# A quarter of each weight tensor's low half made on GpSimd instead of VectorE, in a graph layer followed by a mixture of experts

### What is the reference?

```python
mask = (adj > 0)                      # adj: 2048 x 2048 int32
agg = mask @ layernorm(x) / maximum(deg, 1)
h0 = relu(concat(xn @ W_self + b_self, agg @ W_nb + b_nb) @ W_comb + b_comb)
x = x + h0
# then, on layernorm(x): B=1, S=2048, H=256, I=1024, E=8 experts, K=2
gate_probs = softmax(x @ gate_w + gate_b)
top_v, top_i = top_k(gate_probs, K)
top_w = softmax(top_v)
for e in range(E):
    ce = sum(where(top_i == e, top_w, 0))
    h = relu(x @ w1[e] + b1[e])
    ye = h @ w2[e] + b2[e]
    out = out + ce * ye
```

### What was edited?

In the row-tile stage, the second piece of a tensor's low half is cut from 1024 to 512 columns on VectorE. The other 512 columns, the last quarter of the tensor, are made by GpSimd in two instructions: the raw quarter is multiplied by the scale in place, then the high half is subtracted from it. GpSimd does this after `rows_low` and before `dispatch`. `weight_high` waits for this quarter of the tensor before, and so do the engines at the start of the expert stage. The three tensors split in the projection stage are as before.

```diff
@@ block.gpsimd, in the row-tile stage
+            def weight_low(w):
+                hi, lo = wsplit(w)
+                blk, at = quarter_of(w, 3)
+                pool.wait_ge(s_whi, 2 * w + 2)
+
+                raw = raw_w(w)[:, blk, at]
+                pool.tensor_scalar(raw, raw, w_scale[:, w:w + 1].bitcast(F32), None, ALU.mult).then_inc(s_wls, 1)
+                pool.wait_ge(s_wls, w - EARLY + 1)
+                pool.tensor_tensor(lo[:, blk, at], raw, hi[:, blk, at], ALU.subtract).then_inc(s_wlq, 1)
+
...
                 if s >= 2:
                     rows_low(s - 2)
+                if s + EARLY < NT:
+                    weight_low(s + EARLY)
                 for t in SENT.get(s, ()):
                     dispatch(t)
@@ new helper
+        def quarter_of(w, i):
+
+            if w % 2 == 0:
+                return slice(i // 2, i // 2 + 1), slice(i % 2 * I // 2, (i % 2 + 1) * I // 2)
+            return slice(i * KI // 4, (i + 1) * KI // 4), slice(0, D)
@@ block.scalar, weight_high(w)
                 wait(act, s_wlo, w)
+                wait(act, s_wlq, w - EARLY)
                 act.activation(half_of(hi, w, half), half_of(raw_w(w), w, half), ACT.Copy,
@@ block.vector
-            def low_part(w, i):
+            def low_part(w, i, quarter=False):
...
-                ins = dve.scalar_tensor_tensor(out=lo[:, blk], in0=raw_w(w)[:, blk],
+                at = slice(0, width)
+                if quarter:
+
+                    blk, at = quarter_of(w, 2)
+                ins = dve.scalar_tensor_tensor(out=lo[:, blk, at], in0=raw_w(w)[:, blk, at],
                                                scalar=w_scale[:, w:w + 1].bitcast(F32),
-                                               in1=hi[:, blk], op0=ALU.mult, op1=ALU.subtract)
+                                               in1=hi[:, blk, at], op0=ALU.mult, op1=ALU.subtract)
...
                 if low is not None:
-                    low_part(low, 1)
+                    low_part(low, 1, quarter=True)
@@ SyncE, ScalarE and TensorE, before the expert stage
                 wait for s_wlo to reach NT
+                wait for s_wlq to reach NT - EARLY
```

More of the change, by code:

```diff
@@ L253, in gnn_moe_kernel @@
             sem(n) for n in ("s_rt", "s_shift", "s_pexp", "s_vdiff", "s_ediff", "s_chosen", "s_rank", "s_dest", "s_meta"))
-        s_sq, s_fro, s_scl, s_frc, s_scale, s_whi, s_wlo = (
-            sem(n) for n in ("s_sq", "s_fro", "s_scl", "s_frc", "s_scale", "s_whi", "s_wlo"))
+        s_sq, s_fro, s_scl, s_frc, s_scale, s_whi, s_wlo, s_wlq, s_wls = (
+            sem(n) for n in ("s_sq", "s_fro", "s_scl", "s_frc", "s_scale", "s_whi", "s_wlo", "s_wlq", "s_wls"))
         s_sum, s_cnt, s_tab, s_table, s_prm, s_param, s_b2 = (sem(n) for n in ("s_sum", "s_cnt", "s_tab", "s_table", "s_prm", "s_param", "s_b2"))
@@ L389, in _ @@
             sp.wait_ge(s_wlo, NT)
+            sp.wait_ge(s_wlq, NT - EARLY)
             load_up(expert_of(0), w1h_first, 0)
@@ L648, in _ @@
             act.wait_ge(s_wlo, NT)
+            act.wait_ge(s_wlq, NT - EARLY)
             act.wait_ge(s_table, 1)
@@ L1329, in _ @@
             pe.wait_ge(s_wlo, NT)
+            pe.wait_ge(s_wlq, NT - EARLY)
             turn_rows(0, 0, 0)
```

### Where does the old version spend its time?

One profiled execution on the slowest core, in us unless ns is written; L12 is line 12 of the kernel. 1 busy time (PEld: TensorE's weight loads), 2 busy tenths in 40 slices (PEclk: granted clock), 3 DMA queues, 4 the chain that ended last, 5 costly groups with the idle time before them and its releaser, 6 DMA issues.

```text
span 456.5 us, 13293 instructions
## 1 busy us (share of the span) xinstructions
PE 360.2 (79%) x4089; PEld 313.8 (69%) x4090; DVE 287.3 (63%) x759; ACT 222.2 (49%) x471; POOL 160.6 (35%) x203
## 2 busy tenths in 40 slices
PE   0825985888896677299565699999999899999980
PEld 0712552787785666288564589888999799989970
DVE  1594575899998978659436355555655466655550
ACT  1223877578865531155222255554555455555530
POOL 3211000244442787373631123333333333333341
PEclk9966998699997998889978899999999999999996
DMA  7999943766563474564461355544554445454510
GB/s 173 339 375 349 367 92 125 216 147 126 124 130 68 114 160 145 188 220 139 123 191 23 117 142 141 140 131 133 142 139 134 115 144 142 136 137 136 142 14 0
DMA packets 41109, 69.83 MB, mean 153 GB/s; under 512 B 5028, under 2 KB 30824, under 8 KB 40936
## 3 DMA queue, kind: packets, MB, share of 16 engines
q1 hardware_dynamic: 31608, 52.31, 33.2%
q0 software_dynamic: 9456, 16.94, 20.8%
HBM read 45.32 MB, written 12.77 MB: 127 GB/s over the span
## 4 chain that ended last, share of the span: by engine, by line
PE 32%; DMA 23%; DVE 23%; issue 9%; POOL 4%; SPq 3%; ACT 3%; DVEq 1%; POOLq 1%; ACTq 0%
DMA out_dram<-XL,dst_now 17%; PE bank L1311 4%; PE bank L1313 4%; PE bank L1312 4%; PE bank L1322 4%; PE bank L1323 4%; PE bank L1324 4%; DMA XH<-W1S 3%; DVE W1S L782 3%; DVE W2S L782 2%; POOL hslots L479 2%; DMA hrow<-in_x_dram 2%; DVE maskT L693 2%; PE bank L1206 1%; PE bank L1149 1%
## 5 line engine op out<-in xcount | busy, mean ns | idle before, releaser
L656 ACT ACTIVATE raw_last<-bank,biasA,scaleA 128x128 f32<-128x128 f32 x312 | 117.3, 456 | 126.8 <-PE bank L1313 126.8
L1311 PE MATMUL bank<-junk,XH 128*128 128x128 f16 x608 | 119.7, 221 | 17.3 <-DMA XH<-W1S 13.8
L1313 PE MATMUL bank<-junk,W1S 128*128 128x128 f16 x624 | 123.0, 222 | 0.0
L521 POOL DMA_INDIRECT out_dram<-XL,dst_now x39 | 67.8, 1738 | 156.0 <-DMA out_dram<-XL,dst_now 82.2
L1312 PE MATMUL bank<-junk,XH 128*128 128x128 f16 x608 | 119.6, 221 | 0.0
L1322 PE MATMUL bank<-W2S,hrow 128*128 x312 | 86.1, 276 | 6.6 <-DVE hrow L1082 6.6
L1080 DVE CAST hrow<-raw_last 128x512 f16<-128x512 f32 x78 | 33.4, 428 | 89.2 <-ACT raw_last L656 86.6
L1323 PE MATMUL bank<-W2S,hrow 128*128 x312 | 86.1, 276 | 0.0
L1324 PE MATMUL bank<-W2S,hrow 128*128 x312 | 86.0, 276 | 0.0
L1311 PEld LDWEIGHTS bank<-junk,XH 128*128 128x128 f16 x608 | 60.1, 99 | 25.4 <-DMA XH<-W1S 14.9
L1149 PE MATMUL bank<-XH,maskT 128*128 128x257 f16 x256 | 63.5, 288 | 1.7 <-DVE maskT L693 1.1
(11 more groups left out here) (215 smaller groups left out, 614.5 us busy)
## 6 DMA issues: line engine op xcount, KB each, us to landing
XH<-W1S SPq DMA_DIRECT2D x38, 512.0 KB, 3.2
adj_rows<-in_adj_dram POOLq DMA_DIRECT2D x16, 512.0 KB, 5.1
W2S<-in_L_ffn_w_dram SPq DMA_DIRECT2D x8, 1024.0 KB, 13.5
W1S<-in_L_ffn_w_dram SPq DMA_DIRECT2D x7, 1024.0 KB, 12.5
maskT<-hslots SPq DMA_DIRECT2D x39, 132.5 KB, 2.1
hrow<-in_x_dram SPq DMA_DIRECT2D x4, 512.0 KB, 9.9
x<-in_x_dram SPq DMA_DIRECT2D x16, 128.0 KB, 2.3
out_dram<-x SPq DMA_DIRECT2D x16, 128.0 KB, 1.7
```

The source lines that it names most:

```text
L521: pool.indirect_dma_start(out=out, out_offset=AT(ap=dst_now[:, u:u + 1], axis=0), in_=yg[:, u], in_offset=None, bounds_check=N - 1, oob_is ...
L656: ins = act.activation(act32[:, c], src, ACT.Relu, scale=scaleA[:, bass.ds(e, 1)], bias=biasA[:, bass.ds(e, 1), c:c + 1].rearrange("p a c ...
L1311: pe.matmul(dst, hi, xgT[:, u, kd], start=(kd == 0), stop=False)
L1313: ins = pe.matmul(dst, lo, xgT[:, u, kd], start=False, stop=(kd == KD - 1))
```

### How fast was the old version?

| what | value |
|---|---|
| median of 3 runs | 460.17 us (457.63 to 461.77) |
| the profiled execution's own time | 458.33 us |
| its span | 456.5 us |
| mean granted TensorE clock | 0.929 |
| busy share PE, DVE, ACT, POOL | 79%, 63%, 49%, 35% |
| share of the chain that ended last: PE, DMA, DVE, POOL, ACT | 32%, 23%, 23%, 4%, 3% |
| 117 to 123 us (row-tile stage): busy us of 6.00, PE, DVE, ACT, POOL | 5.27, 5.76, 4.86, 2.65 |
| 158 to 167 us (row-tile stage with dispatch): busy us of 9.00, PE, DVE, ACT, POOL | 8.03, 8.43, 3.07, 7.81 |

### What happened to the run time?

The kernel now needs 3.8% more time.

| | before | after |
|---|---|---|
| median | 458.99 us (457.63 to 461.77, 4 runs) | 475.99 us (475.57 to 479.25, 4 runs) |
| span of the profiled execution | 456.5 us | 473.8 us |
| mean granted TensorE clock | 0.929 | 0.917 |

The ratio after to before is 1.0378, 95% interval 1.0306 to 1.045: the change makes the kernel 17 us slower. The loss can be placed with one landmark, the start of ScalarE's high half in iteration 0 and in iteration 9, the last of the steady iterations ahead of dispatch.

What follows compares the result with a forecast made beforehand. VectorE was taken to set the row-tile pace, every 6.1 us; with the change a GpSimd loop would. Plus 4 us in ten iterations and plus 4 with dispatch, less one or so in the expert stage, gave 467 us, range 457 to 475.

Steps and rivals of the forecast that it cites:

- direction: Whole kernel: slower; chances slower by over 1% 0.65, within 1% 0.22, faster by over 1% 0.13.
- 0.6 us to gain in each of nine iterations: Row-tile stage: halving VectorE's second low-half piece removes about 0.6 us per iteration, at best 5 to 6 us in all.
- the faster side of the forecast (456 us): GpSimd's two instructions under 1.5 us together, meeting no VectorE piece: period 5.6 us, minus 5, plus 2 with dispatch.
- a loop with GpSimd: Row-tile stage: ScalarE's high half waits for GpSimd, closing a loop of about 6.2 us with hand-overs.
- Scaling 512 columns in place: GpSimd, row-tile stage: first new instruction, put at 0.7 to 1.0 us.
- The subtraction: GpSimd, row-tile stage: second new instruction, 512 columns, about 1.2 us, since 256 columns take 0.66 us.
- one way round: Row-tile loop: high half 2.0 us, VectorE's first piece 1.28, rows_low 0.66, scaling and subtraction 2.1; about 6.2 us.
- 6.5 us in ten iterations, plus 4 us: Row-tile stage: period taken as 6.5 us out of 6.2 to 6.9, plus 0.4 us in each of ten iterations.
- let the two engines hold each other up: Row-tile stage: GpSimd's new instructions and VectorE pieces of 0.65 us can stretch each other, giving a period of 6.2 to 6.9 us.
- 2.1 us in front of the scatters in each of iterations 11 and 12: Iterations with dispatch: GpSimd is itself the path, so its new work adds 2.1 us each, plus 4 us.
- iteration 10's in a gap: Iteration 10, with dispatch: GpSimd's 2.1 us of new work fits into a gap.
- let the expert stage take up about 1 us: Expert stage: may take up one us or so of the plus 8 us lost before it.

### Why was the prediction wrong in size, though not in direction?

**The main cause.** The change moves 512 columns per tensor to GpSimd and makes ScalarE's next high half wait for them, because the high half is written over the data that GpSimd still reads. That wait closes a loop through ScalarE, TensorE and GpSimd of 7.2 to 7.5 us per iteration, where VectorE had set 6.1. With GpSimd doing the same two instructions on other data and no wait, the kernel took 463.21 us; with that one wait put back, 476.06 us, the time of the change (475.99). The wait is therefore worth 12 to 13 us. The rest is GpSimd's work in the iterations with scatters: dropping the three pairs of iterations 10 to 12 from the kernel without the wait took it from 463.21 to 456.53 us. In order: VectorE relieved alone -2.3 us (456.87), GpSimd's instructions without the wait +6.3 us (463.21), the wait +12.9 us (476.06), together the 17 us.

**What bounded the kernel.** The prediction put VectorE on the path of the row-tile stage, with 0.6 us to gain in each of nine iterations, 5 to 6 us in all. VectorE was on the path, as the chain of the kernel before shows, in which VectorE's low pieces follow each other at this distance:

```profile
117.36 1.28 DVE W2S L782
...
123.47 1.27 DVE W1S L782
```

But the gain was over-sized. With the quarter left out altogether, so that VectorE was relieved and nothing added, the kernel took 456.87 us, 2.3 us less than before. Its iterations came every 5.95 us instead of 6.1, TensorE and ScalarE then waiting for each other, and VectorE's halved piece took 0.75 and 1.22 us in turn, not 0.65 each time. Iterations 0 to 9 became 3.0 us shorter, but 1.5 of these lie in one iteration (7.95 to 6.47 us), in which the granted clock was 0.65 before and 0.83 here. Up to the first scatter of iteration 13 it was 4.7 us, of which 3.2 were lost again behind it, at a lower granted clock (0.88 against 0.90 over the first 70 us of output). In the kernel's time the relief was worth 2.3 us. The iterations of before gave a bound: TensorE idled only 0.7 us of 6.1, in its wait for ScalarE, and ScalarE 1.15 us. This did not decide the outcome, but it made the faster side of the forecast (456 us) nearly unreachable.

**The loop.** That ScalarE's wait would close a loop with GpSimd was foreseen, and that it would be longer than 6.1 us; the terms were too small. Scaling 512 columns in place was put at 0.7 to 1.0 us, with no row for it, and measured 1.56 (2.06 when VectorE's low piece ran beside it). The subtraction was put at 1.2 and measured 1.16. The pair took 2.8 us, not 2.1. Without the scaling the iterations were 6.4 us apart and the kernel took 462.88 us, so the whole instruction, the last but one before the hand-over, carries 13 us, beside the scatters too. The 0.6 to 0.9 us by which it had been under-sized is a third to a half of it, so by proportion (an estimate that no run tested) 5 to 7 us, most of the distance from the 467 us forecast to 476.

**The second branch of the loop.** The prediction counted one way round: high half, VectorE's piece, GpSimd's subtraction for the finished rows (`rows_low`), scaling, subtraction. The trace has nearly that one (6.75 us): `rows_low` waits for ScalarE's copy of the rows and is stretched beside VectorE's piece to 1.19 us, which comes to about the same sum, by luck. In five of nine iterations it has a longer one (7.62 to 8.89 us; 7.73 where the clock stayed full), in which GpSimd first waits for TensorE's transposes before it may load the next adjacency rows, and then has the load, the two small instructions of the row scale, `rows_low`, scaling and subtraction in a row. The prediction let the new work start where `rows_low` had ended before, and did not count the adjacency load, its wait for TensorE and the row scale that stand ahead of it in GpSimd's program; but the new work stood last in that order and its user stood next. So the step that failed is the length of this loop: 6.5 us in ten iterations, plus 4 us, was forecast, and 7.2 to 7.5 us, plus 10.6 us over iterations 0 to 9, was measured.

**TensorE's clock may have added some.** One of these iterations took 8.9 us (high half at 97.82 to the next at 106.71). TensorE had waited 0.96 and 1.58 us shortly before, and its granted clock fell below full speed, where in the kernel before it stood at 1.00 from 90 to 135 us. Windows of the kernel after (busy us of each engine, then granted clock, DMA share, GB/s), the second and third being the slow ones:

```profile
90.00:94.00 4.00, 3.04 (x31) 2.49 (x27) 1.91 (x5) 2.93 (x4) 2.63 (x5) 1.00 0.78 158
94.00:98.00 4.00, 2.42 (x17) 2.09 (x17) 3.76 (x10) 2.20 (x4) 3.62 (x3) 0.59 0.52 107
98.00:102.00 4.00, 4.00 (x26) 3.21 (x25) 3.30 (x6) 2.05 (x2) 0.37 (x1) 0.55 0.09 33
```

A granted clock of 0.55 is near the lower of the two levels, 1.2 GHz. Against the steady mean of 7.24 us this iteration lost 1.7 us. The next two took 7.72 and 8.10 us, with a clock of 0.79 from 110 to 118 us. No run isolated this, and that the waits brought the clock down is not shown; the kernel before had one long iteration too, 7.95 us, at 0.65 from 82 to 90 us, where the kernel after had 0.84 and 7.62 us.

**Sharing between VectorE and GpSimd.** The prediction let the two engines hold each other up and took part of the longer period from it. The holding up is real: GpSimd's one-column multiplication for the row scale (`nmr`) takes 0.26 us alone and 1.02 beside VectorE's low piece (131.72 to 132.74 us, the piece 131.32 to 132.61). The Trainium skill, in "SBUF — State Buffer", section "SBUF: two separate sides", says that VectorE's instructions with two SBUF inputs and GpSimd's share one pair of ports as an exclusive lock, so that the one that starts later waits for the other's end; the stretched durations here agree. But as a cause of the loss by itself it fell: with GpSimd doing all its new work and no wait, iterations 0 to 9 took 52.7 us, against 52.8 with no such work. Inside the loop it lies in somebody's wait: in one of the longer iterations scaling and subtraction took 2.06 and 1.43 us instead of 1.56 and 1.16. No run took it out of there.

**Dispatch.** The prediction put 2.1 us in front of the scatters in each of iterations 11 and 12, 4 us, with iteration 10's in a gap. From iteration 9 to the end the change lost 6.6 us, 6.2 of them up to the first scatter of iteration 13. The mechanism held: in GpSimd's timeline of the kernel after there is no idle time between its new pair and the scatters,

```profile
182.66 1.57 POOL L507 TENSOR_SCALAR raw_last<-raw_last,w_scale 128x512 f32<-128x512 f32 x1
184.31 1.15 POOL L509 TENSOR_TENSOR W2S<-raw_last,W2S 128x512 f16<-128x512 f32 x1
185.64 1.09 POOL L486 DMA_INDIRECT hslots<-hrow,dest_i  x1 [0.17 <-issue]
```

The first scatters of iterations 10, 11 and 12 lie 10.75 and 10.62 us apart, against 8.56 and 8.16 before: 4.7 us for the two pairs, where 4 had been forecast for them. The other 1.6 us lie ahead of the first scatter of iteration 10, which came 20.5 us after iteration 9's high half and 18.9 before. There nothing had been forecast. The new pair did fit into the gap (GpSimd waited 0.33 us for VectorE's destinations behind it, 2.41 before); what came late were the destinations, and why was not followed up. With the last three quarters given back to VectorE the stretch took 41.8 us against 42.3 before, so all of its loss is from them; that kernel's time fell by only 3.2 us, to 472.78, as from the first scatter of iteration 13 to the end it took 286.2 us against 281.5, with a granted clock of 0.85 against 0.90 over the first 70 us of output. The forecast also let the expert stage take up about 1 us. It took up none: GpSimd's row scale of iteration 13, the first behind the new work, started at 190.56 us against 173.57 before, 17.0 us later, and the span ended 17.3 us later.

### What carries over to other kernels?

Work moved to an idle engine is not off the path if another engine must wait for it: add up the whole round from the hand-over to the next hand-over, in the program order of the receiving engine, with everything that stands ahead of the new work there, and compare that with the period, not the engine's busy share with its idle share. Before taking work off the engine that sets the pace, read how much the next loop has in hand: here 0.2 us of a hoped-for 0.6 was all there was to win. Give a duration that no row shows a wide range; this one, 0.7 to 1.0 us against 1.56, was in the loop in every iteration.

### What did the hardware show that was not expected?

GpSimd's one-input scaling of 512 float32 columns in place took 1.56 us, more than its two-input subtraction of as many columns with a float16 input and output, 1.16 us; with a repeated input of zeros and the output elsewhere it took 1.56 us as well, so working in place is not what makes it slow. Doubling the columns of the subtraction from 256 to 512 took it from 0.63 to 1.16 us, about 2.1 ns per column. The Trainium skill, in "GPSIMD Engine Reference", section "4.1 Engine selection", calls GpSimd about 2 times slower than VectorE for two-input work and close to line rate for one input. The first part fits here only roughly (1.16 us against 0.74 for VectorE's scaling and subtraction of 512 columns in one instruction), the second does not: the one-input instruction was the slower one, and the measurement decides.
